# Adding the biases of q, k and v as three bf16 parts by one bf16 matmul of depth 3

### What is the reference?

```python
x = x + attn_a(layernorm(x), ...)          # gated linear attention
x = x + ffn(layernorm(x), ...)             # FP4-quantised, inner size 704
x = x + attn_b(layernorm(x), ...)          # causal softmax attention, 16 heads, sequence 512
x = x + ffn(layernorm(x), ...)

def attn_b(qkv, Wq, bq, Wk, bk, Wv, bv, Wo, bo):
    q = (qkv @ Wq.T + bq).reshape(B, S, NUM_HEADS, D_HEAD)
    k = (qkv @ Wk.T + bk).reshape(B, S, NUM_HEADS, D_HEAD)
    v = (qkv @ Wv.T + bv).reshape(B, S, NUM_HEADS, D_HEAD)
    q, k = apply_rope(q, cos, sin), apply_rope(k, cos, sin)
    ...
```

### Which lines change?

The bias rows are loaded into three partitions, the same row in each, as float32. At the end of `gla` VectorE makes from them one bf16 tile of three partitions: the first row holds the bias rounded to bf16, the second the remainder rounded to bf16, the third what then remains. Columns 0, 1 and 2 of the identity matrix pick which of the three lands in which partition. The row of ones becomes three rows of ones in bf16, and the two bias matmuls of each tile are bf16 products of depth 3. Scratch for the split are rows 0 to 2 of buffers of the phase (`qd`, `qs`, `q0`, `f`, `delta`) that are no longer in use.

```diff
@@ ffn_phase, tensor engine: project_qk and project_v
-                nc.tensor.matmul(proj.bank(c, "qk"), mem["ones_row"][:, :], proj.w["bias"][:, 0:2 * D],
+                nc.tensor.matmul(proj.bank(c, "qk"), mem["ones_rows"][:, :], proj.w["bias"][:, 0:2 * D],
                                  start=False, stop=True).then_inc(done["p_qk_mm"], 1)
...
-                nc.tensor.matmul(proj.bank(c, "v")[:, 0:D], mem["ones_row"][:, :], proj.w["bias"][:, 2 * D:3 * D],
+                nc.tensor.matmul(proj.bank(c, "v")[:, 0:D], mem["ones_rows"][:, :], proj.w["bias"][:, 2 * D:3 * D],
                                  start=False, stop=True).then_inc(done["p_v_mm"], 1)
@@ gla_phase
+        bias_part, bias_left = ([ap[0:3].rearrange("p a n -> p (a n)") for ap in pair] for pair in ((qd, qs), (q0, f)))
+        bias_sum = delta[0:3].rearrange("p a n -> p (a n)")
@@ gla_phase, vector engine
+            def split_bias():
+
+                rows, to = loads["bias"], attention["w"]["bias"]
+                dve.wait_ge(*loads["att"])
+                V.tensor_copy(bias_part[0], rows[:]).then_inc(done["bias0"], 1)
+                dve.wait_ge(done["bias0"], 1)
+                V.tensor_tensor(bias_left[0], rows[:], bias_part[0],
+                                ALU.subtract).then_inc(done["bias_left0"], 1)
+                V.tensor_scalar(bias_sum, bias_part[0], ident[0:3, 0:1], None,
+                                ALU.mult).then_inc(done["bias_sum0"], 1)
+                dve.wait_ge(done["bias_left0"], 1)
+                V.tensor_copy(bias_part[1], bias_left[0]).then_inc(done["bias1"], 1)
+                dve.wait_ge(done["bias1"], 1)
+                V.tensor_tensor(bias_left[1], bias_left[0], bias_part[1],
+                                ALU.subtract).then_inc(done["bias_left1"], 1)
+                dve.wait_ge(done["bias_sum0"], 1)
+                V.scalar_tensor_tensor(bias_sum, bias_part[1], ident[0:3, 1:2], bias_sum, ALU.mult,
+                                       ALU.add).then_inc(done["bias_sum1"], 1)
+                dve.wait_ge(done["bias_left1"], 1)
+                dve.wait_ge(done["bias_sum1"], 1)
+                V.scalar_tensor_tensor(to[:], bias_left[1], ident[0:3, 2:3], bias_sum, ALU.mult, ALU.add)
...
             in_slots(slot, -2, tiles + 2, DEEP)
+            split_bias()
             add_output(tiles - 1)
@@ gla_phase, gpsimd: constants
-                G.memset(mem["ones_row"][:], 1.0).then_inc(done["made"], 1)
+                G.memset(mem["ones_rows"][:], 1.0).then_inc(done["made"], 1)
@@ hybrid_block
-               "minus_half": sb("minus_half", [P, 1]), "ones_row": sb("ones_row", [1, P])}
+               "minus_half": sb("minus_half", [P, 1]), "ones_rows": sb("ones_rows", [3, P], BF16)}
...
-        att_w = {"qkv": wt("qkv", [P, KD, 3 * D]), "bias": wt("bias", [1, 3 * D]),
+        att_w = {"qkv": wt("qkv", [P, KD, 3 * D]), "bias": wt("bias", [3, 3 * D], BF16),
...
+            bias = early("bias_rows", [3, 3 * D])
...
+                att_loads += [(att_w["qkv"][:, :, n * D:(n + 1) * D], by_rows(b[wm])),
+                              (bias[:, n * D:(n + 1) * D],
+                               b[bm].rearrange("(a n) -> a n", a=1).to_broadcast([3, D]))]
```

More of the change, by code:

```diff
@@ L2297, in hybrid_block @@
                      "filled": sem("att_filled")}
[L2298 to L2302, removed]
         fronts = front_buffers(lambda name, shape: sb("front_" + name, shape))
@@ L2310, in hybrid_block @@
             masks = early("masks", [P, 2, P])
+            bias = early("bias_rows", [3, 3 * D])
+            att_loads = [(att_w[n][:], consts[n]) for n in ("cos", "sin")]
+            for n, (wm, bm) in enumerate((("Wq", "bq"), ("Wk", "bk"), ("Wv", "bv"))):
+                att_loads += [(att_w["qkv"][:, :, n * D:(n + 1) * D], by_rows(b[wm])),
+                              (bias[:, n * D:(n + 1) * D],
+                               b[bm].rearrange("(a n) -> a n", a=1).to_broadcast([3, D]))]
+            att_loads += [(att_w["wo"][:], by_rows(b["Wo"])), (att_w["bo"][:], to_all(b["bo"]))]
             w = {"qk": early("gla_w_qk", [P, 2, KD, D]), "v": early("gla_w_v", [P, KD, D]),
@@ L2338, in hybrid_block @@
                              2 * HK * D // WEIGHT_PIECE: (rows_loaded["down"], 16)}
-            loads = {"masks": masks_loaded, "score_masks": masks,
+            loads = {"bias": bias, "att": (att_loaded, 16 * len(att_loads)), "masks": masks_loaded, "score_masks": masks,
                      "later_counts": [(att_loaded, 16 * len(att_loads))], "x": x_loaded, "rows": rows_of_piece,
```

### What did one profiled run look like?

One profiled execution on the slowest core, in us unless ns is written; L12 is line 12 of the kernel. 1 busy time (PEld: TensorE's weight loads), 2 busy tenths in 40 slices (PEclk: granted clock), 3 DMA queues, 4 the chain that ended last, 5 costly groups with the idle time before them and its releaser, 6 DMA issues. The chain is left out here.

```text
span 609.9 us, 8931 instructions; the slowest of 8 cores (601.3 to 609.9 us)
## 1 busy us (share of the span) xinstructions
PE 506.7 (83%) x2898; PEld 333.0 (55%) x2898; DVE 427.0 (70%) x1041; ACT 239.7 (39%) x521; POOL 263.4 (43%) x397
## 2 busy tenths in 40 slices
PE   4566977897895788999889769999999986889976
PEld 3456967787773455655545534443444324556653
DVE  2779899888665589866417678798678622779861
ACT  3434224422114211223656615556566773111210
POOL 3678778877553275775623100000000112556540
PEclk9877678767769789999989889999999999989987
DMA  8900000000001100000000000000000000000000
GB/s 218 257 21 1 1 2 0 2 1 1 2 0 35 35 1 0 2 0 0 2 0 1 1 3 2 3 2 2 2 0 2 3 1 1 1 9 10 17 17 18
DMA packets 8116, 10.28 MB, mean 17 GB/s; under 512 B 963, under 2 KB 7622, under 8 KB 8006
## 3 DMA queue, kind: packets, MB, share of 16 engines
q1 hardware_dynamic: 8070, 9.71, 6.2%
HBM read 8.59 MB, written 1.05 MB: 16 GB/s over the span
## 5 line engine op out<-in xcount | busy, mean ns | idle before, releaser
L1987 DVE TENSOR_REDUCE att_maxes<-att_MX 128x1 f32<-128x512 f32 (+3 forms) x192 | 93.6, 549 | 21.6 <-PE att_MX L2124 15.1
L2099 ACT ACTIVATE att_PT<-att_ST 128x512 f32<-128x512 f32 (+3 forms) x192 | 83.2, 492 | 37.7 <-PE att_ST L2157 26.4
L2121 PE MATMUL att_MX<-att_KT,att_QT 128*128 128x512 bf16 (+3 forms) x192 | 60.9, 337 | 7.2 <-DVE att_maxes L1987 3.3
L2154 PE MATMUL att_ST<-att_QT,att_KT 128*128 128x512 bf16 (+3 forms) x192 | 60.6, 328 | 2.8 <-ACT att_PT L2099 2.3
L1535 PE MATMUL gla_score_ps<-gla_qq,gla_kk 128*128 128x64 f32 x224 | 52.4, 366 | 9.8 <-POOL gla_ks L1250 7.5
L2062 POOL TENSOR_TENSOR x_all<-x_all,att_w_bo 128x256 f32<-128x256 f32 x8 | 5.8, 726 | 122.8 <-DVE x_all L2022 122.7
L1535 PEld LDWEIGHTS gla_score_ps<-gla_qq,gla_kk 128*128 128x128 f32 x224 | 50.0, 275 | 14.4 <-issue 9.1
L705 PE MATMUL ffn_shared_ps<-wdT,ffn_hqT 128*128 128x256 f32 x192 | 53.1, 422 | 1.9 <-ACT ffn_hqT L562 1.9
L705 PEld LDWEIGHTS ffn_shared_ps<-wdT,ffn_hqT 128*128 128x128 f32 x192 | 37.4, 208 | 20.1 <-issue 10.2
L601 PE MATMUL ffn_gate_ps<-wgT,ffn_xqT 128*128 128x352 f32 x128 | 45.8, 505 | 0.9 <-ACT ffn_xqT L568 0.9
L156 POOL TENSOR_TENSOR ffn_h<-ffn_h,ffn_hmagic 128x704 f32<-128x704 f32 x16 | 26.8, 1675 | 43.7 <-DVE ffn_hmagic L149 43.7
(11 more groups left out here) (224 smaller groups left out, 1225.2 us busy)
## 6 DMA issues: line engine op xcount, KB each, us to landing
att_KT<-const_fills SPq DMA_DIRECT2D x1, 1024.0 KB, 13.3
att_QT<-const_fills SPq DMA_DIRECT2D x1, 1024.0 KB, 6.9
out<-x_all SPq DMA_DIRECT2D x8, 128.0 KB, 1.7
x_all<-x SPq DMA_DIRECT2D x1, 768.0 KB, 10.3
att_QT<-L_ffn_w_down SPq DMA_DIRECT2D x1, 704.0 KB, 10.8
att_QT<-L_ffn_w_gate SPq DMA_DIRECT2D x1, 640.0 KB, 7.4
att_QT<-L_ffn_w_up SPq DMA_DIRECT2D x1, 640.0 KB, 8.6
gla_mask<-const_level_masks SPq DMA_DIRECT2D x1, 448.0 KB, 10.2
```

What stands on the lines that cost most here:

```text
L1987: VE.tensor_reduce(maxes[:, ph, hh, i % HALF_TILES, half:half + 1], MX[:, u % UNIT_RING, 0:unit_keys(i, half)[0]], AX.X, ALU.max).then_inc ...
L2099: A(PT[:, m % 2, hh, cs:QHALF], ST[:, (GROUP * m + hh) % SCORE_RING, cs:QHALF], ACT.Exp, scale=SCALE_B).then_inc(done["exp"], 1)
L2121: last = mm(MX[:, u % UNIT_RING, 0:keys], QT[:, PHASES[ph][0], h, at:at + P], KT[:, h, k_first:k_first + keys], start=True, stop=not masked)
L2154: last = mm(ST[:, n % SCORE_RING, cs:QHALF], KT[:, h, kt * P:(kt + 1) * P], QT[:, qh, h, cs:QHALF], start=True, stop=not diag)
```

### How long did it take before?

| | |
|---|---|
| median of 3 runs | 612.15 us (611.18 to 635.21) |
| the profiled execution's own time | 611.68 us |
| span of its cores | 601.3 to 609.9 us |
| mean granted TensorE clock | 0.881 to 0.894 |
| busy: PE, PEld, DVE, ACT, POOL | 506.7, 333.0, 427.0, 239.7, 263.4 us |
| `gla` | from 0 to about 199 us |
| `ffn1` | from about 199 to 355 us; tiles projected from about 255 us |
| `att` | from about 355 us |

### What was expected?

TensorE was taken to set the pace in the projecting part of the first feed-forward phase. From 612.15 us, minus 8.3 for shorter bias products, plus 4.1 exposed on VectorE before it: about 608 us, range 603.5 to 612.5.

### Faster or slower?

The edit cost 1.1% of the run time.

The changed kernel took 618.31 us (median of 4 runs, 617.64 to 618.84) against 612.15 us: ratio 1.0108, 95% interval 1.009 to 1.0126, so 1.1% slower. The number can't be understood without one fact: an execution can have cores whose mean TensorE clock is lower than that of the others, and in each of these four, four to six of the eight cores had a mean clock of 0.841 to 0.844 instead of 0.88. Two further measurements, on two chips, each beside the kernel before, gave the same kernel a ratio of 0.9858 (0.9727 to 0.999) and of 0.9885 (0.9863 to 0.9906). In the latter no core of its six executions had such a clock, and the median was 604.85 us against 612.03 us.

The account below looks back on a forecast made before the run.

Parts of the forecast that it names:

- Its named risk: Projecting slots held by ScalarE, VectorE and GpSimd exchange: only 3 of 9.6 us gained, split costs 6, ending at 615 us; no separate chance.
- The bias products save 1.2 us a tile: Projecting part of first feed-forward phase: bf16 products save about 0.75 us on queries and keys, 0.45 on values per tile.
- 8.3 of these 9.6 us count: Eight tiles save 9.6 us: about 4.5 count in the tail, 3.5 to 4 of 4.8 in slots with feed-forward work.
- The split costs 5.6 us, of which 4.1 are exposed: End of the phase before, on VectorE: seven dependent operations over 768 elements, about 5.6 us, against 1.51 us idle there.
- Depth 3 costs no more than depth 1: Bf16 bias products: depth of 3 rows or 1 taken as free, since columns set duration; 0.38 us for 512 columns.

### Why was the prediction wrong, point by point?

**What made the measured time 1.1% longer (618.31 against 612.15 us) is TensorE's clock on four to six cores, not the work that the change adds.** In the profiled execution of the changed kernel the granted clock of four cores fell to 0.81 at about 209.5 us and did not rise above it in the first feed-forward phase, which took 160.2 to 160.4 us on them and 145.6 to 147.1 us on the other four. Those four finished at 615.0 to 616.4 us, the others at 598.0 to 603.4 us. The prediction gave 608 us with a range up to 612.5 us, and the step that failed is its sum of a gain of 8.3 us from shorter bias products and a cost of 4.1 us for making the three parts: it took the granted clock of the kernel before as given and had no term for a core that runs nearly the whole phase at 0.81. Its named risk, 615 us from an exchange between engines and a slow split, is not what happened.

**The lower clock is not shown to be brought by the change.** The fall came at about 209.5 us, 50 us before the first bias product of the phase on those cores (260 to 261 us), so the bf16 products did not start it. The split (the making of the three bf16 parts) did not either, as far as counting goes. There were two more measurements, a second on one chip and a third on another, each with the kernel before run beside the others. In the second, cores with a mean clock below 0.865 showed in 7 of 13 executions of the kernel before, in 3 of 5 with the split alone, in 2 of 5 with the bf16 products alone, in 2 of 4 with the whole change and in 6 of 10 with the whole change and TensorE kept busy during the split. In the third it was 2 of 17 before and 0 of 6 after. These counts are too small to exclude that the change makes the lower clock somewhat more or less frequent. Why all four executions of the first measurement had it, where three of four of the kernel before beside them took 611.2 to 612.2 us, stays open: it may be chance, or the chip or moment of that measurement. The Trainium skill, "TensorE: Matmul & The Clock Gate", section "Seeing it yourself", describes a peak-current limit that takes a die to 13/16 of the clock (0.8125) once three of its cores run dense matmuls. The level agrees with the 0.81 here; the extent does not, as two cores of each die fell and two kept a mean clock of 0.88. Nor does the condition alone: all eight cores run this kernel's matmuls, and in the third measurement 15 of 17 executions of the kernel before had no core with a low mean clock. The measurement decides.

**With all cores at their usual clock the direction was right and the gain was under-sized.** In the third measurement the change took 612.03 to 604.85 us, a ratio of 0.9885 (0.9863 to 0.9906). The prediction had -8.3 us in the feed-forward phase and +4.1 us before it, -4.2 in all; the median core measured 4.9 us later at the start of the phase, 12.5 us less in it (158.2 to 145.7) and 1.9 us less in the attention behind it (162.1 to 160.2), -9.5 in all. The time of the kernel, which is that of the slowest of eight cores, fell by 7.2 us. Two terms that the sum did not have, 3.3 and 1.9 us from falls of the clock that no longer came, are more than half of the 9.5 us. What it did have comes out at 9.2 - 4.9 = 4.3 us, and that this is so near the forecast 4.2 is luck: the gain and the cost were both too low, by 0.9 and 0.8 us.

- *The bias products save 1.2 us a tile.* Right. The 512-column product went from 1.12 to 0.38 us, the 256-column one from 0.69 to 0.28 us, and the period of the last slots of the phase, which hold projection work alone, fell from 7.25 to 6.10 us. ScalarE's wait for the product went from 1.00 to 0.27 us.
- *8.3 of these 9.6 us count, as other engines are close behind TensorE in the slots that still hold feed-forward work.* A little low: 9.2 us count. The period of those slots fell too, from 13.60 to 12.44 us, so nearly the whole saving counts there as well. Core 0 of the kernel before and core 0 of the changed kernel in the first measurement both have a single short fall of the clock between their first and their last bias product (at 307.8 and at 304.9 us), and they took 156.3 and 147.1 us for the phase.
- *What the sum missed* is that seven of eight cores of the kernel before lost time to a fall of the clock to 0.5 (1.2 GHz), behind a pause of TensorE of 2.58 to 2.68 us at about 303 us. With 16 transposes put into that pause and nothing else changed, the kernel before took 608.94 us, a ratio of 0.9955 (0.9942 to 0.9969), and the median core 154.9 us for the phase against 158.2 us: 3.3 us, which with the 9.2 us of the products are the 12.5 us. In the changed kernel 18 of the 20 cores with a trace and a mean clock near 0.88 do not have that fall, though they have a pause of 2.51 to 2.68 us there; what decides it was not isolated, and the length of the pause does not. Of the 1.9 us in the attention phase 1.4 us arise in its last 8 us, where six cores of the kernel before have a fall of the clock to 0.5 about 153.6 us after the start of the phase. In the 64 core traces of the eight profiled executions, each core with a fall there took 161.6 to 162.7 us for the attention, each core without one 159.7 to 160.4 us. The other 0.5 us arise in the first 15 us, where both kinds of cores have falls, at different moments. This was read from the traces and not tried.
- *The split costs 5.6 us, of which 4.1 are exposed.* A little low: 6.4 us and 4.9 us. With the split alone the phase behind it started at 201.4 us instead of 196.3 us (median core) and took 158 us as before. The two scalar-tensor-tensor operations took 1.00 us each instead of 0.86, the first cast 1.07 us where the second, of the same form, took 0.54, and the first subtraction 1.36 us where the second took 0.95. The first cast and the first subtraction overlap GpSimd's addition and subtraction on `front_xn` (190.71 to 192.54 us). The Trainium skill, "SBUF — State Buffer", section "Who interferes with whom", says that VectorE and GpSimd share one pair of ports, and whoever comes second waits; the trace agrees, with 0.53 and 0.41 us more on just the two operations of the split that overlap GpSimd's.
- *Depth 3 costs no more than depth 1.* Right as far as the rows go: the product of depth 3 took 0.38 us, as did a bf16 product of 512 columns of depth 128.

### What carries over to other kernels?

Price a faster piece at the rows' durations, then look at the granted clock around it: here the 9.2 us from shorter products came with 3.3 and 1.9 us from two falls of the clock that no longer came, together as large as the 4.9 us of added work. Before an outcome of a per cent on eight cores is explained by the code, list span and clock of every core and the moment at which they part; if the clock parts first, and ahead of the changed instructions, count how often it does so without the change. Work that was moved to VectorE just before a phase barrier was paid in full here beyond the idle time that stood there (6.4 less 1.5 us, 4.9 us), and there is more idle time to be had at the start of the next phase (4.26 us on VectorE on core 0 of the kernel before, as it waits for the first gate and up products), which was not tried.

### What did the runs show of the hardware that was not expected?

- A third level of TensorE's clock beside the half and the full one (1.2 and 2.4 GHz): on some cores 0.81 for 104 us on end, and nothing higher for 167 us, while cores of the same die were at 1.00 for most of that time. In the changed kernel it cost 15 us in a phase of 146 us. Low mean clocks (below 0.865) came to cores in pairs (0 and 1, 2 and 3, and so on) and to different pairs from one execution to the next. Executions of the kernel before that had such cores took 621.95 to 658.34 us instead of 612; they have no trace, and the mean of 0.77 in the longest, lower than one phase at 0.81 gives, is not explained.
- Behind a pause of TensorE of 2.58 to 2.68 us its clock fell to 0.5 for 3.4 to 10.3 us on seven of eight cores, which cost the median core 3.3 us of a phase, and 16 transposes of the identity (1.92 us of TensorE) took that away. The same pause of 2.58 us left the eighth core at full clock, and 18 of 20 cores of the changed kernel kept it behind 2.51 to 2.68 us: the length of the pause alone did not decide.
